# A two-layer transformer block on eight cores: three-valued weights made in the last expert's step, the layer output joined tile by tile in four banks, and the second layer's queries and feed-forward reordered

### Which function is being tuned?

```python
xn = _layernorm(x)
x = x + _L0_attn_ref(xn, ...) + _L0_ffn_ref(xn, ...)
xn = _layernorm(x)
x = x + _L1_attn_ref(xn, ...) + _L1_ffn_ref(xn, ...)

# experts of layer 0: F = 512, all 16 computed here, weighted by a gate that is 0 for those not chosen
hidden = gelu(einsum('bld,efd->blef', x, w1) + b1)
exp_out = einsum('blef,edf->bled', hidden, w2) + b2
# feed-forward of layer 1
def _quantize(W):
    gamma = jnp.mean(jnp.abs(W))
    return jnp.clip(jnp.round(W / (gamma + EPS)), -1.0, 1.0)
h = relu(einsum('bsd,fd->bsf', x, _quantize(W1)) + b1)
out = einsum('bsf,df->bsd', h, _quantize(W2)) + b2
```

### What was edited?

- The three-valued weights are made in the last step (`s = 15`), both matrices one after the other, and ScalarE's copy of the first moves from step 8 to after the loop.
- Output chunk 3 of the last expert is one float32 matmul. The input is put into four banks, one for each tile, ahead of the last expert's output; the sum of experts and attention is added ahead of its chunk 3; and its gated product is made and added tile by tile, with the statistics of a tile following it.
- In layer 1 the second slot's queries are split after the first two key planes and transposed after score unit 1; the values are copied by ScalarE; and the eight feed-forward chunks stand one each behind score units 3 to 10, where they had been four behind unit 5 and four behind unit 11.

```diff
-FFN_AFTER = {5: 0, 11: 1}
+FFN_FROM = 3
...
+        def y_tile(i):
+            return ps[:, S_BANK + i, 0:D]
...
             copy(att_t[:, 0:1], out_cls[:, :]).then_inc(att_done, 1)
             bring_table(ACT.Exp)
+            act.wait_ge(tern_ready, 2)
+            copy(q1_r[:, :], q1[:, 0, :]).then_inc(q1_ready, 1)
...
+            act.wait_ge(small_full, SMALL.index("qkv") + 1)
+            act.wait_ge(nat1_ready, 4)
+            copy(vals1[:, :, :].rearrange("p t (k d) -> p t k d", d=VW)[:, :, :, 0:HD],
+                 bank(SMALL_BANK)[:, 0:TT * 2 * GW].rearrange("p (t c) -> p t c", t=TT)[:, :, GW:2 * GW]
+                 .rearrange("p t (k d) -> p t k d", d=HD)).then_inc(small_read, 1)
             act.wait_ge(stack1_full, 3)
             copy(q1_st[:, 0, :], ps[:, NAT_BANK + 1, :]).then_inc(stack1_act, 1)
...
-                if s in (4, 5):
-                    ternary(s - 4)
+                if s == E - 1:
+                    ternary(0)
+                    dve.wait_ge(tern_ready, 1)
+                    ternary(1)
             gated(E - 2)
-            split_w2(E - 1)
-            for f in SPLIT_EARLY:
-                split_hidden(E - 1, f)
 
             dve.wait_ge(att_done, 1)
             dve.wait_ge(acc_done, E - 2)
             v.tensor_tensor(acc[:, :], acc[:, :], att_t[:, :], ALU.add).then_inc(att_added, 1)
-            gated(E - 1)
-            dve.wait_ge(yT_full, 1)
-            y = bank(T_BANK).rearrange("p (t d) -> p t d", t=TT)
+            dve.wait_ge(gate_arrived[(E - 1) // GATE_GROUP], 16)
+            dve.wait_ge(chunk_done, E * FC)
+            dve.wait_ge(acc_done, E - 3)
             for i in range(TT):
+                part = slice(i * P, (i + 1) * P)
+                v.scalar_tensor_tensor(out=prod[:, (E - 1) % 2, part], in0=bank(Y_BANK)[:, part], scalar=b2[:, E - 1:E],
+                                       in1=gate_b[:, (E - 1) % (2 * GATE_GROUP), part], op0=ALU.add, op1=ALU.mult
+                                       ).then_inc(last_part, 1)
+            y = ps[:, S_BANK:S_BANK + TT, 0:D]
+            for i in range(TT):
+                dve.wait_ge(yT_full, i + 1)
                 ins = v.bn_stats(st[:, i, :], y[:, i, :])
...
+            split_query(0)
             dve.wait_ge(stack1_full, 1)
             v.tensor_tensor(k1_st[:, 0:2, :], ...).then_inc(stack1_dve, 1)
+            split_query(1)
...
-                if f in SPLIT_CHUNKS:
+                if f in SPLIT_CHUNKS and s < E - 1:
...
-            for f in range(FC):
+            for i in range(TT):
+                mm(y_tile(i), ident, x_in[:, i, :], start=True, stop=False)
+            for f in range(FC - 1):
                 output(E - 1, f)
-            mm(bank(T_BANK), ident, x_in[:, :, :].rearrange("p t d -> p (t d)"), start=True, stop=False)
...
             pe.wait_ge(att_added, 1)
-            join(acc)
-            pe.wait_ge(prod_full, E)
-            ins = join(prod[:, (E - 1) % 2, :], last=True)
-            ins.then_inc(yT_full, 1)
+            for i in range(TT):
+                mm(y_tile(i), acc[:, i * P:(i + 1) * P], ident, start=False, stop=False)
+            output(E - 1, FC - 1)
+            for i in range(TT):
+                pe.wait_ge(last_part, i + 1)
+                mm(y_tile(i), prod[:, (E - 1) % 2, i * P:(i + 1) * P], ident, start=False, stop=True).then_inc(yT_full, 1)
...
             for u in NATS_OF[0]:
                 scores1(u)
-                if u in FFN_AFTER:
-                    ins = ffn(FFN_AFTER[u])
-                    if u == max(FFN_AFTER):
+                if u == 1:
+                    query_stack(1)
+                if 0 <= u - FFN_FROM < SLOTS1 * FC:
+                    ins = ffn(u - FFN_FROM)
+                    if u - FFN_FROM == SLOTS1 * FC - 1:
                         ins.then_inc(ffn_full, 1)
                 elif u % 2:
                     keep_busy(3, SMALL_BANK)
```

More of the change, by code:

```diff
@@ L251, in build @@
         (w2_high, w2_ready, hid_high, hid_low) = sems("w2_high w2_ready hid_high hid_low")
-        (w1_high, w1_ready, h_full, gelu_done, chunk_done, prod_full, acc_done) = sems(
-            "w1_high w1_ready h_full gelu_done chunk_done prod_full acc_done")
+        (w1_high, w1_ready, h_full, gelu_done, chunk_done, prod_full, acc_done, last_part) = sems(
+            "w1_high w1_ready h_full gelu_done chunk_done prod_full acc_done last_part")
         (qk_full, v_full, v_ready, nat_ready, stackT_full, stack_act, stack_dve, s_full, nm_ready, shiftT_full, shift_ready,
@@ L276, in build @@
         FFN_BANK = T_BANK + 3
+        X2T_BANK, XQ_BANK = MISC, PV1_BANK
         def bank(i):
             return ps[:, i, :]
+        def y_tile(i):
+            return ps[:, S_BANK + i, 0:D]
         def quad():
@@ L510, in _ @@
                 chore(CHORES.get((s, 2)))
-                if s == E // 2:
-                    act.wait_ge(tern_ready, 2)
-                    copy(q1_r[:, :], q1[:, 0, :]).then_inc(q1_ready, 1)
             act.wait_ge(o_full, 1)
@@ L521, in _ @@
             bring_table(ACT.Exp)
+            act.wait_ge(tern_ready, 2)
+            copy(q1_r[:, :], q1[:, 0, :]).then_inc(q1_ready, 1)
             act.wait_ge(x2T_full, 1)
-            copy(x2_t[:, :], bank(T_BANK + 1)).then_inc(x2T_done, 1)
+            copy(x2_t[:, :], bank(X2T_BANK)).then_inc(x2T_done, 1)
             act.wait_ge(xn2_ready, TT)
-            copy(x2, bank(T_BANK).rearrange("p (t d) -> p t d", t=TT)).then_inc(x2_ready, 1)
+            copy(x2, ps[:, S_BANK:S_BANK + TT, 0:D]).then_inc(x2_ready, 1)
             act.wait_ge(stack1_full, 2)
@@ L850, in _ @@
             dve.wait_ge(xq_full, 1)
-            v.tensor_copy(xq_t, bank(T_BANK + 2)[:, 0:SLOTS1 * P]).then_inc(xq_ready, 1)
+            v.tensor_copy(xq_t, bank(XQ_BANK)[:, 0:SLOTS1 * P]).then_inc(xq_ready, 1)
             dve.wait_ge(xq_ready, 1)
@@ L878, in _, with split_query @@
             rotate(rope_q, rot_q, qs, cos_q, sin_q)
-            for n in range(SLOTS1):
+            def split_query(n):
                 rq = rope_q[:, n, :].rearrange("p (b d) -> p b d", d=HD)
@@ L884, in _ @@
                 v.tensor_tensor(nq[:, :, up], rq, nq[:, :, lo].bitcast(F32), ALU.subtract).then_inc(nat1_ready, 1)
-            v.tensor_copy(vals1[:, :, :].rearrange("p t (k d) -> p t k d", d=VW)[:, :, :, 0:HD],
-                          kv[:, :, GW:2 * GW].rearrange("p t (k d) -> p t k d", d=HD)).then_inc(small_read, 1)
+            split_query(0)
             dve.wait_ge(stack1_full, 1)
@@ L1191, in _ @@
                     output(s - 1, 3)
-            for f in range(FC):
+            for i in range(TT):
+                mm(y_tile(i), ident, x_in[:, i, :], start=True, stop=False)
+            for f in range(FC - 1):
                 output(E - 1, f)
-            mm(bank(T_BANK), ident, x_in[:, :, :].rearrange("p t d -> p (t d)"), start=True, stop=False)
[L1198 to L1202, removed]
-            pe.wait_ge(att_added, 1)
-            join(acc)
-            pe.wait_ge(prod_full, E)
-            ins = join(prod[:, (E - 1) % 2, :], last=True)
-            ins.then_inc(yT_full, 1)
+            pe.wait_ge(att_added, 1)
+            for i in range(TT):
[4 more added lines that the diff above has]
+                mm(y_tile(i), prod[:, (E - 1) % 2, i * P:(i + 1) * P], ident, start=False, stop=True).then_inc(yT_full, 1)
             for i in range(KEEP_UP):
-                mm(bank(T_BANK + 1)[:, 0:P], ones[:, :], ones[:, :], start=True, stop=True)
+                mm(bank(X2T_BANK)[:, 0:P], ones[:, :], ones[:, :], start=True, stop=True)
             for i in range(TT):
                 pe.wait_ge(xn2_ready, i + 1)
-                ins = tr(bank(T_BANK + 1)[:, i * P:(i + 1) * P], xn[:, i, :], ident)
+                ins = tr(bank(X2T_BANK)[:, i * P:(i + 1) * P], xn[:, i, :], ident)
             ins.then_inc(x2T_full, 1)
@@ L1219, in _ @@
                 for k, i in enumerate(SEL_FROM[n]):
-                    ins = mm(bank(T_BANK + 2)[:, n * P:(n + 1) * P], xn[:, i, :], pick_ident[:, k, :], start=k == 0, stop=k == 1)
+                    ins = mm(bank(XQ_BANK)[:, n * P:(n + 1) * P], xn[:, i, :], pick_ident[:, k, :], start=k == 0, stop=k == 1)
             ins.then_inc(xq_full, 1)
@@ L1252, in _, with query_stack @@
             keep_busy(10, NAT_BANK + 1)
-            for n in range(SLOTS1):
-                if n:
-                    pe.wait_ge(stack1_act, 2)
+            def query_stack(n):
                 pe.wait_ge(nat1_ready, 4 + 2 * n)
@@ L1260, in _ @@
                 ins.then_inc(stack1_full, 1)
+            query_stack(0)
             def scores1(u):
@@ L1318, in weigh1, with ffn @@
                 ins.then_inc(pv1_full, 1)
-            def ffn(k):
+            def ffn(i):
+                k, f = divmod(i, FC)
                 out = bank(FFN_BANK)[:, k * D:(k + 1) * D]
[L1323 to L1327, removed]
+                if i == 0:
+                    pe.wait_ge(f_done, FC)
+                if f == 0:
```

(2 more changed lines are left out.)

### What does the profiler show before the change?

The page is one execution under the profiler, slowest core; times in us unless marked ns, Lnnn a source line. Parts: engine busy times, 40 slices in busy tenths (PEclk is TensorE's granted clock), DMA queues, the critical chain, the costliest instruction groups (busy, mean ns, idle before and its releaser), DMA issues.

```text
span 225.5 us, 3670 instructions; the slowest of 8 cores (219.5 to 225.5 us)
## 1 busy us (share of the span) xinstructions
PE 209.7 (93%) x1357; PEld 134.7 (60%) x1357; DVE 145.0 (64%) x361; ACT 124.0 (55%) x191; POOL 42.6 (19%) x52
## 2 busy tenths in 40 slices
PE   8579999899999889999999999999898899899993
PEld 8455776666666546666756755655477766553342
DVE  1637687376788876876776776555456986666012
ACT  2114664467976767779779688674501330064650
POOL 7020210222233222422332332242200000000000
PEclk9965999999999999999999999999999999999998
DMA  6697073111216203115312022010000000000000
GB/s 132 119 359 269 6 307 151 54 55 43 93 48 234 93 0 97 44 52 171 144 61 93 6 90 94 0 49 1 0 0 3 0 0 3 0 0 0 0 3 25
DMA packets 7206, 16.35 MB, mean 72 GB/s; under 512 B 899, under 2 KB 1924, under 8 KB 6676
## 3 DMA queue, kind: packets, MB, share of 16 engines
q1 hardware_dynamic: 6724, 15.50, 20.5%
q10 hardware_dynamic: 464, 0.61, 1.8%
HBM read 15.94 MB, written 0.16 MB: 71 GB/s over the span
## 4 chain that ended last, share of the span: by engine, by line
PE 83%; DVE 10%; issue 4%; DMA 2%
PE ps L1036 19%; PE ps L1012 7%; PE ps L1014 6%; PE ps L1013 6%; PE ps L1268 3%; PE ps L1304 3%; PE ps L1316 3%; PE ps L1103 2%; PE ps L1031 2%; PE ps L1141 2%; PE ps L1127 2%; DVE mx L896 2%; DMA x_in<-in_x 2%; PE ps L1033 2%; PE ps L1123 2%
## 5 line engine op out<-in xcount | busy, mean ns | idle before, releaser
L458 ACT ACTIVATE hid_f<-ps,cols 128x512 f32<-128x512 f32 x64 | 42.1, 677 | 33.0 <-PE ps L1014 33.0
L1036 PE MATMUL ps<-hid_f,w_f 128*128 128x512 f32 x96 | 50.3, 609 | 2.4 <-issue 2.4
L1012 PE MATMUL ps<-xh_t,w_l 128*128 128x512 f32 x64 | 39.8, 622 | 0.0
L447 ACT ACT_TABLE_LOAD x26 | 33.4, 1283 | 0.5
L393 POOL TENSOR_TENSOR w_l<-w_f,w_h 128x512 fp32r<-128x512 f32 x16 | 20.4, 1277 | 69.0 <-ACT w_h L413 69.0
L406 POOL TENSOR_TENSOR acc<-acc,prod 128x512 f32<-128x512 f32 x14 | 17.7, 1267 | 50.6 <-DVE prod L661 50.6
L1014 PE MATMUL ps<-xl_t,w_h 128*128 128x512 f32 x64 | 25.7, 402 | 0.0
L1013 PE MATMUL ps<-xh_t,w_h 128*128 128x512 f32 x64 | 25.6, 401 | 0.0
L1036 PEld LDWEIGHTS ps<-hid_f,w_f 128*128 128x128 f32 x96 | 16.7, 188 | 7.7 <-issue 4.7
L674 DVE TENSOR_TENSOR w_l<-w_f,w_h 128x128 fp32r<-128x128 f32 x16 | 20.1, 1256 | 0.5
L896 DVE TENSOR_REDUCE mx<-ps 128x1 f32<-128x512 f32 (+1 forms) x24 | 15.6, 687 | 6.6 <-PE ps L1270 6.0
(11 more groups left out here) (233 smaller groups left out, 336.4 us busy)
## 6 DMA issues: line engine op xcount, KB each, us to landing
w_f<-in_w SPq DMA_DIRECT2D x32, 256.0 KB, 2.9
gate_b<-gates_scratch SPq DMA_DIRECT2D x4, 1024.0 KB, 5.7
cb<-in_c_b SPq DMA_DIRECT2D x1, 960.0 KB, 11.7
wts<-in_wts SPq DMA_DIRECT2D x1, 672.0 KB
turns<-in_c_rope SPq DMA_DIRECT2D x1, 512.0 KB, 12.7
x_in<-in_x SPq DMA_DIRECT2D x1, 256.0 KB, 3.9
wt_loc<-in_wt_loc ACTq DMA_DIRECT2D x1, 256.0 KB, 5.1
wt_cls<-in_wt_cls SPq DMA_DIRECT2D x1, 256.0 KB, 10.3
```

The lines of the kernel that those rows point to most:

```text
L447: nc.scalar.activation(table[:, 1:2], table[:, 0:1], func).then_inc(table_in, 1)
L458: ins = nc.scalar.activation(hid_f[:, u % RING, :], bank(H_BANK + u % 2), ACT.Gelu, bias=b1[:, u:u + 1])
L1012: mm(dst, w1_l[:, s % 2, fs], xh_t[:, :], start=True, stop=False)
L1036: mm(bank(Y_BANK), w2_f[:, s % WBUF, f * P:(f + 1) * P], hid_f[:, u % RING, :], start=f == 0, stop=f == FC - 1).then_inc(chunk_done, 1)
```

### What were the times without the change?

| what | value |
|---|---|
| median of 3 runs | 227.42 us (227.37 to 228.05) |
| the profiled execution, its own time | 227.32 us |
| its span, slowest core (core 6) | 225.5 us |
| spans of the eight cores | 219.5 to 225.5 us |
| mean granted TensorE clock of the cores | 0.973 to 0.998 |
| TensorE busy (PE) | 209.7 us, 93% |
| VectorE busy (DVE) | 145.0 us, 64% |
| ScalarE busy (ACT) | 124.0 us, 55% |
| GpSimd busy (POOL) | 42.6 us, 19% |
| chain that ended last, by engine | PE 83%, DVE 10%, issue 4%, DMA 2% |

### Faster or slower?

Faster: a run takes 2.3% less time than it did.

The changed kernel takes 222.41 us (median of 4 runs, 221.93 to 222.72) against 227.74 us (227.37 to 228.27) for the kernel before: ratio 0.9765, 95% interval 0.9738 to 0.9792.

What follows compares the result with a forecast made beforehand. TensorE was taken to bound the kernel, with short waits for VectorE. Gains 0.9 + 0.3 + 0.5 + 0.4 + 1.0 = 3.1 us, less 0.2: 227.4 - 2.9 = 224.5 us, between 222.9 and 226.4.

Steps and rivals of the forecast that it cites:

- The weights delay the gated product: Expert loop, steps 4 and 5: moving the three-valued weights removes chain gaps of 0.44 and 0.45 us, 0.9 us together.
- Up to as much again may follow: Expert loop: up to another 0.9 us may follow, as the attention unit's VectorE work comes earlier; 0.3 us counted.
- Nothing to pay in the last step: Step 15: VectorE has room for the weights ahead of the product it waits for, so nothing is charged.
- The input join moves into the gap at the loop's end: Loop's end: the 0.86 us input join moves into TensorE's 0.95 us idle time; 0.5 us estimated to stay as gain.
- Layer 1's first scores 0.4 us earlier: Layer 1: values on ScalarE and second slot's queries behind the first key planes start the first scores 0.4 us earlier.
- One chunk behind each unit: Layer 1: single feed-forward chunks mostly fit beside one maximum, replacing blocks that idle VectorE 1.17 us; 1.0 of 2.3 us gained.
- 0.2 us for new small waits: Whole kernel: 0.2 us deducted from the summed gain of 3.1 us for new small waits.
- The way to the other side: Layer 1 chunks make TensorE late, gaining nothing there; granted clock falls after the loop, costing over 3 us: 228.5 us.

### Why was the prediction right in direction and too small?

The forecast was 224.5 us, between 222.9 and 226.4, and the changed kernel took 222.41 us. The main cause of the measured 5.3 us is that the three-valued weights left steps 4 and 5 of the expert loop, which became 2.74 us shorter. With them put back alone the changed kernel took 225.34 us instead of 222.41. Most of that (1.67 us of the loop's 2.74) is neither the 2.8 us that they occupy on VectorE (which the loop's 2.74 us equal by chance) nor the gaps of 0.44 us that they cause directly, but a collision that those gaps bring about: a small VectorE product (128x48, both inputs in SBUF) then starts just behind a GpSimd operation and stands still until that one ends, 1.03 and 1.20 us instead of 0.21. The kernel before, with nothing changed but GpSimd's operation held back in the two steps, took 226.01 us instead of 227.53, and the changed kernel with the weights put back and GpSimd held back took 223.66 us instead of 225.34.

Why a slip of 0.44 us is enough: the two operations are released along different ways. GpSimd's follows ScalarE (exponential, table load, two gelus, copy) and VectorE's product follows TensorE. Counted from the first gated product of either profile, GpSimd's operation of step 5 started at 33.15 us before (70.80 - 37.65) and at 33.14 us after (70.44 - 37.30): it did not move. The product started at 33.47 us before (71.12 - 37.65) and at 32.98 us after (70.28 - 37.30): it moved by 0.49 us, about the 0.44 us that TensorE had waited for the late gated product. So their order turned round, and with it who waits. TensorE waits for the maxima that stand behind the product.

The Trainium skill says of this, in "SBUF — State Buffer", section "Who interferes with whom": "A DVE instruction with two SBUF inputs contends with a GpSimd instruction that reads SBUF", and the order of issue decides who is blocked. The trace agrees: the product took 1.03 us behind GpSimd's operation and 0.21 us ahead of it, and the transpose with one SBUF input took 0.38 us beside it as elsewhere. That GpSimd can be the blocked one is shown by no run here: its operation took 1.29 us in the one order and 1.28 us in the other.

Point by point:

- *The weights delay the gated product; two gaps of 0.44 us, 0.9 us in all, go.* Right, and the size nearly: with the collision taken away, having the weights there costs the loop 1.07 us.
- *Up to as much again may follow since the attention unit's work comes earlier; 0.3 us counted.* This step failed. It was guessed as a general easing of at most 0.9 us. The runs showed a collision with GpSimd in its place, worth 1.67 us in the loop: the 1.4 us by which that exceeds the 0.3 counted are most of the 2.1 us between forecast and result. The trace of before had it: the chain ran through the scaling product for 1.04 us in step 5 and 1.21 us in step 6, in eight other steps the same product took 0.21 us, and TensorE waited 1.4 us for what came behind it. An operation of one shape with two durations should have been traced to its neighbour.
- *Nothing to pay in the last step.* Right: VectorE still sat idle for 1.14 us ahead of the gated product there.
- *The input join moves into the gap at the loop's end, 0.5 us of 0.86 stay.* The trace shows 0.51 us. The last expert's float32 chunk took 0.88 us as against 0.78 us for the split one, and the four product tiles 1.13 us as against 0.75 us for one piece. No run isolated this term.
- *Layer 1's first scores 0.4 us earlier.* 0.50 us to the first maximum in the traces; not isolated either.
- *One chunk behind each unit gives 1.0 of 2.3 us.* The stretch gave 1.33 us, and blocks put back alone cost 1.46 us: 0.3 to 0.4 us too little was counted. The idle time between maxima fell from 2.34 us to 1.12 us: 0.19 us behind the query transposes, and 0.43 and 0.50 us behind the two chunks that carry a bias row with them. The other chunks cost nothing, since a score unit and a chunk took 0.57 us of TensorE against 0.69 us for a maximum.
- *0.2 us for new small waits.* None shows beyond the terms above. TensorE does wait anew, 0.5 us for the first product tile, but the 0.51 us saved at the loop's end has that in it already.
- *The way to the other side: TensorE late for each maximum, and a fall of the granted clock that costs over 3 us.* Neither came. Six of the eight chunks left no gap ahead of the next maximum, and the slowest core's mean granted clock was 0.976, as against 0.974 before. The price of over 3 us had no row behind it.

The two spans differ by 5.4 us, 2.5 us more than the 2.9 us of the forecast. Of these the loop accounts for 1.5 us, slot 0's maxima for 0.3 us, the way to the first of them for 0.1 us, and the deduction that was not needed for 0.2 us. The remaining 0.35 us lies ahead of the first gated product, in a part that the change does not touch and that varies by 6 us between the cores of one execution.

### What carries over to other kernels?

When a group of like operations has two durations in the trace, look for what ran on the neighbouring engine beside the longer ones, and count the difference, where the chain that ended last runs through it, as a price of the order, to be won or lost by a shift of a few tenths of a microsecond. Side work on an engine with idle time on average belongs where its next consumer waits for something else; here that was the last step, and the same operations, 2.8 us long, delayed nothing there: VectorE still waited 1.14 us for TensorE behind them. In the second layer, where VectorE's maxima set the pace, feed-forward work in pieces that fit beside one maximum did better than in blocks of four, by 1.46 us.

### What did the hardware show that was not expected?

- An added wait made the kernel 1.5 us faster: GpSimd's operation of 1.27 us is not on the path, but blocked one that is.
- Much smaller VectorE operations are held up too. With GpSimd's operation moved behind the normalisation, a cast of 8 columns (96x8, SBUF to SBUF) started while it ran and took 0.24 us, ending 0.03 us after it; in the steps where GpSimd was idle the same cast took 0.17 us.
- The maximum over PSUM beside the same GpSimd operation took 1.18 us, as it did everywhere.
- The same block stands in nearly every step of both kernels, off the path. VectorE's subtraction of 128x128 (L674, two SBUF inputs) took 0.29 us in the two steps in which GpSimd was idle, and 1.39 or 1.40 us in the 14 others of the kernel before, where it started 0.01 to 0.03 us behind GpSimd's sum (L406). In the changed kernel, too, it took 1.39 to 1.41 us in the steps with that sum, and TensorE waited for nothing there between 60 and 90 us. So some 15 us of VectorE's 145 us of busy time before are standing still, and the long duration can be the usual one.

```profile
38.57 0.29 DVE L674 TENSOR_TENSOR w_l<-w_f,w_h 128x128 fp32r<-128x128 f32 x1
...
57.79 1.27 POOL L406 TENSOR_TENSOR acc<-acc,prod 128x512 f32<-128x512 f32 x1 [2.70 <-DVE prod L661]
57.81 1.39 DVE L674 TENSOR_TENSOR w_l<-w_f,w_h 128x128 fp32r<-128x128 f32 x1
```
